# Moving two normalisations from GpSimd to ScalarE at the end of a graph-attention layer

### What is the reference?

```python
hi = h @ W1_w[:384] + dep_emb @ W1_w[384:] + W1_b      # [:, :, None, :]
hj = h @ W2_w[:384] + dep_emb @ W2_w[384:] + W2_b      # [:, None, :, :]
A = softmax(where(adj != 0, sum(hi * hj, -1), -1e9), axis=2)
h_syn = relu((A @ h) @ gcn_w + gcn_b)
r = x + h_syn @ Wo_w + Wo_b
out = (r - mean(r)) / sqrt(var(r) + 1e-5)
```

### What was edited?

GpSimd's norms of tiles 3 and 5 become norms of ScalarE. Tile 3's statistics, which VectorE took with two instructions, are now taken as those of tiles 4 and 5 are: the residual add also sums the row, and ScalarE takes the sum of squares and the square root. The last tile's residual no longer goes to slot 3 of `res` but to a part of `h_sb` that is free by then, and so no longer waits for tile 3's norm; only its second half waits for that norm, because `rstd` and `mean_var` of slot 3 are written after it. GpSimd keeps the small `shift` operations. The order on ScalarE and VectorE in the tail is new.

```diff
--- before.py
+++ after.py
@@ -53,7 +53,8 @@
     ACT_NORMS = GROUPS * TILES - 2
     SQUARE = 32
     HALF = HID // 2
-    SUMMED = 2
+    FIRST_SUMMED = GROUPS * TILES // 2 - 1
+    SUMMED = 3
     YW = HID + 2
 
     ctx = ExitStack()
@@ -106,6 +107,8 @@
         products = sb("products", [P, HID])
         z_last = sb("z_last", [P, KC, TOK])
         h_sb = sb("h_sb", [P, KC, TOK])
+
+        last_res = h_sb[:, 0, 0:HID]
         z_sb = (h_sb, z_last)
         h_hi = [sb(f"h_hi{g}", [P, KC, TOK], F32R) for g in range(GROUPS)]
         h_lo = [sb(f"h_lo{g}", [P, KC, TOK], F32R) for g in range(GROUPS)]
@@ -242,7 +245,6 @@
             sem("half_out_done"), sem("half_res_ready"), sem("half_stats_ready"))
         shift_ready = sem("shift_ready")
         norm_done = sem("norm_done")
-        pool_norm_done = sem("pool_norm_done")
         last_norm_done = sem("last_norm_done")
 
         type_cols_zeroed, type_col_ready = sem("type_cols_zeroed"), sem("type_col_ready")
@@ -332,10 +334,8 @@
                 if t == 0 and g == GROUPS - 1:
                     greatest = greatest_type(sp)
 
-                if n in (TILES - 1, TILES + 1):
-                    sp.wait_ge(pool_norm_done, 1 if g == 0 else 2)
-                elif n < ACT_NORMS:
-                    sp.wait_ge(norm_done, min(n + 1, TILES))
+                if n < ACT_NORMS:
+                    sp.wait_ge(norm_done, n + 1)
                 else:
                     sp.wait_ge(last_norm_done, n - ACT_NORMS + 1)
                 o = slice(0, HID if n < GROUPS * TILES - 1 else HID // 2)
@@ -394,11 +394,7 @@
                 pool.wait_ge(xn_in[g], 16)
                 for t in range(TILES):
                     bias_tile(g, t)
-            def pool_norm(g, t):
-                nc.gpsimd.tensor_scalar(normed[g][:, t, :], res[:, t, :], mean_var[:, t, 0:1], rstd[:, t:t + 1],
-                                        ALU.subtract, ALU.mult).then_inc(pool_norm_done, 1)
-
-            for n in range(TILES):
+            for n in range(FIRST_SUMMED):
                 pool.wait_ge(aggr_ready, n + 1)
                 nc.gpsimd.tensor_scalar(var_eps[:, n:n + 1], mean_var[:, n, 1:2], LN_EPS, None,
                                         ALU.add).then_inc(var_ready, 1)
@@ -406,17 +402,14 @@
                 nc.gpsimd.tensor_tensor(rstd[:, n:n + 1], var_eps[:, n:n + 1], minus_half[:, n:n + 1],
                                         ALU.pow).then_inc(rstd_ready, 1)
                 pool.wait_ge(rstd_ready, n + 1)
-                if n < TILES - 1:
-                    nc.gpsimd.tensor_scalar(shift[:, n:n + 1], mean_var[:, n, 0:1], rstd[:, n:n + 1], -1.0, ALU.mult,
-                                            ALU.mult).then_inc(shift_ready, 1)
-                else:
-                    pool_norm(0, n)
-
-            pool.wait_ge(last_rstd_ready, 1)
-            nc.gpsimd.tensor_scalar(shift[:, 0:1], mean_var[:, 0, 0:1], rstd[:, 0:1], -1.0, ALU.mult,
-                                    ALU.mult).then_inc(last_shift_ready, 1)
-            pool.wait_ge(last_rstd_ready, 2)
-            pool_norm(GROUPS - 1, 1)
+                nc.gpsimd.tensor_scalar(shift[:, n:n + 1], mean_var[:, n, 0:1], rstd[:, n:n + 1], -1.0, ALU.mult,
+                                        ALU.mult).then_inc(shift_ready, 1)
+
+            for n in range(FIRST_SUMMED, ACT_NORMS):
+                t = n % TILES
+                pool.wait_ge(last_rstd_ready, n - FIRST_SUMMED + 1)
+                nc.gpsimd.tensor_scalar(shift[:, t:t + 1], mean_var[:, t, 0:1], rstd[:, t:t + 1], -1.0, ALU.mult,
+                                        ALU.mult).then_inc(last_shift_ready, 1)
 
             def part():
                 for g in range(GROUPS):
@@ -499,27 +492,27 @@
 
             def norm_tile(n):
                 g, t = divmod(n, TILES)
-                if n < TILES:
+                if n < FIRST_SUMMED:
                     act.wait_ge(shift_ready, n + 1)
                 else:
-                    act.wait_ge(last_shift_ready, n - TILES + 1)
+                    act.wait_ge(last_shift_ready, n - FIRST_SUMMED + 1)
                 nc.scalar.activation(normed[g][:, t, :], res[:, t, :], ACT.Identity, bias=shift[:, t:t + 1],
                                      scale=rstd[:, t:t + 1]).then_inc(norm_done, 1)
 
             def summed_deviation(n):
 
-                t = n % TILES
-                act.wait_ge(first_mean_ready, t + 1)
+                t, i = n % TILES, n - FIRST_SUMMED
+                act.wait_ge(first_mean_ready, i + 1)
                 nc.scalar.activation(products[:], res[:, t, :], ACT.Square, bias=mean_var[:, t, 0:1], scale=-1.0,
-                                     accum_out=square_sum[:, t:t + 1]).then_inc(square_sum_ready, 1)
-                act.wait_ge(square_sum_ready, t + 1)
+                                     accum_out=square_sum[:, i:i + 1]).then_inc(square_sum_ready, 1)
+                act.wait_ge(square_sum_ready, i + 1)
                 act.wait_ge(eps_ready, 1)
-                nc.scalar.activation(std[:, t:t + 1], square_sum[:, t:t + 1], ACT.Sqrt, bias=eps[:, 0:1],
+                nc.scalar.activation(std[:, t:t + 1], square_sum[:, i:i + 1], ACT.Sqrt, bias=eps[:, 0:1],
                                      scale=1.0 / HID).then_inc(std_ready, 1)
 
             def deviation(n):
                 t = n % TILES
-                act.wait_ge(last_mean_ready, n - TILES - SUMMED + 1)
+                act.wait_ge(last_mean_ready, n - FIRST_SUMMED - SUMMED + 1)
                 act.wait_ge(eps_ready, 1)
                 nc.scalar.activation(std[:, t:t + 1], mean_var[:, t, 1:2], ACT.Sqrt,
                                      bias=eps[:, 0:1]).then_inc(std_ready, 1)
@@ -549,13 +542,15 @@
             norm_tile(0)
             attnT_part(1)
             relu_part(1)
-            for n in range(1, TILES - 1):
+            for n in range(1, FIRST_SUMMED):
                 norm_tile(n)
-            for n in range(TILES, TILES + SUMMED):
+            for n in range(FIRST_SUMMED, FIRST_SUMMED + SUMMED):
                 summed_deviation(n)
-            norm_tile(TILES)
-            for n in range(TILES + SUMMED, GROUPS * TILES):
-                deviation(n)
+            norm_tile(FIRST_SUMMED)
+            norm_tile(FIRST_SUMMED + 1)
+            deviation(FIRST_SUMMED + SUMMED)
+            norm_tile(FIRST_SUMMED + 2)
+            deviation(FIRST_SUMMED + SUMMED + 1)
             act.wait_ge(last_norm_done, GROUPS * TILES - ACT_NORMS + 1)
             act.dma_start(out[GROUPS - 1, :, TILES - 1, HID // 2:HID],
                           normed[GROUPS - 1][:, TILES - 1, HID // 2:HID]).then_inc(stored, 16)
@@ -776,7 +771,7 @@
 
             def variance(n):
                 t = n % TILES
-                dve.wait_ge(std_ready, n - TILES + 1)
+                dve.wait_ge(std_ready, n - FIRST_SUMMED + 1)
                 nc.vector.reciprocal(rstd[:, t:t + 1], std[:, t:t + 1]).then_inc(last_rstd_ready, 1)
 
             def layer_norm(n):
@@ -793,7 +788,6 @@
             layer_norm(1)
             layer_norm(2)
             h_split(1)
-            layer_norm(3)
 
             def later_residual(n):
                 g, t = divmod(n, TILES)
@@ -814,12 +808,15 @@
                 g, t = divmod(n, TILES)
                 dve.wait_ge(out_done, n + 1)
                 dve.wait_ge(xb_ready, n + 1)
-                dve.wait_ge(norm_done, n - TILES + 1)
-                nc.vector.scalar_tensor_tensor(out=res[:, t, :], in0=last_out_ps[t], scalar=1.0, in1=xb[g][:, t, :],
+                if n >= TILES:
+                    dve.wait_ge(norm_done, n - TILES + 1)
+                i = n - FIRST_SUMMED
+                source = row_ps[:, t, 0:HID] if n < TILES else last_out_ps[t]
+                nc.vector.scalar_tensor_tensor(out=res[:, t, :], in0=source, scalar=1.0, in1=xb[g][:, t, :],
                                                op0=ALU.mult, op1=ALU.add,
-                                               accum_out=res_sum[:, t:t + 1]).then_inc(res_sum_ready, 1)
-                dve.wait_ge(res_sum_ready, t + 1)
-                nc.vector.tensor_scalar(mean_var[:, t, 0:1], res_sum[:, t:t + 1], 1.0 / HID, None,
+                                               accum_out=res_sum[:, i:i + 1]).then_inc(res_sum_ready, 1)
+                dve.wait_ge(res_sum_ready, i + 1)
+                nc.vector.tensor_scalar(mean_var[:, t, 0:1], res_sum[:, i:i + 1], 1.0 / HID, None,
                                         ALU.mult).then_inc(first_mean_ready, 1)
 
             def half_residual(n, h):
@@ -828,27 +825,29 @@
                 dve.wait_ge(half_out_done, h + 1)
                 if h == 0:
                     dve.wait_ge(xb_ready, n + 1)
-                    dve.wait_ge(pool_norm_done, 1)
                 source = row_ps[:, t, o] if h == 0 else col_ps[:, 0, 0:HALF]
-                nc.vector.tensor_tensor(res[:, t, o], source, xb[g][:, t, o], ALU.add).then_inc(half_res_ready, 1)
```

(22 more changed lines are left out.)

### Where does the old version spend its time?

One profiled execution on the slowest core, in us unless ns is written; L12 is line 12 of the kernel. 1 busy time (PEld: TensorE's weight loads), 2 busy tenths in 40 slices (PEclk: granted clock), 3 DMA queues, 4 the chain that ended last, 5 costly groups with the idle time before them and its releaser, 6 DMA issues.

```text
span 65.4 us, 1492 instructions; the slowest of 8 cores (64.4 to 65.4 us)
## 1 busy us (share of the span) xinstructions
PE 57.0 (87%) x556; PEld 52.1 (80%) x556; DVE 42.2 (65%) x128; ACT 31.6 (48%) x71; POOL 28.8 (44%) x40
## 2 busy tenths in 40 slices
PE   3999899999999999999999999999999999970000
PEld 3999689699998888898899899999978999960000
DVE  1050839999989700076398079999897999899100
ACT  0561233545099945413943593343994980971000
POOL 5525000675069996900069990001507803949000
PEclk9999999999999999999999999999999999999985
DMA  0898999999998965100000000000003006024550
GB/s 0 228 216 186 292 260 315 305 371 356 306 308 312 241 205 218 45 5 0 10 0 0 0 10 0 0 0 0 5 0 120 10 0 241 0 100 143 186 184 8
DMA packets 4535, 8.48 MB, mean 130 GB/s; under 512 B 621, under 2 KB 3502, under 8 KB 4526
## 3 DMA queue, kind: packets, MB, share of 16 engines
q1 hardware_dynamic: 4016, 7.83, 38.2%
q10 hardware_dynamic: 510, 0.53, 3.0%
HBM read 6.79 MB, written 1.57 MB: 128 GB/s over the span
## 4 chain that ended last, share of the span: by engine, by line
PE 66%; DVE 11%; DMA 11%; SPq 3%; issue 1%; DVEq 0%
DMA w2T_sb<-in_w21T_dram 11%; PE row_ps L952 9%; PE row_ps L954 9%; PE row_ps L953 9%; PE front_ps L1060 5%; PE row_ps L977 4%; PE front_ps L1094 3%; PE front_ps L952 3%; PE row_ps L982 3%; PE front_ps L954 3%; PE front_ps L953 3%; PE row_ps L1114 3%; DVE xT_lo L623 2%; PE row_ps L973 2%; SPq L314 2%; PE front_ps L1132 2%
## 5 line engine op out<-in xcount | busy, mean ns | idle before, releaser
L385 POOL TENSOR_TENSOR xb<-xb,wo_b_sb 128x384 f32<-128x384 f32 x8 | 8.0, 1039 | 6.2 <-DVE attn L687 5.6
L372 POOL TENSOR_TENSOR gcn_lo<-gcn_sb,gcn_hi 128x384 fp32r<-128x384 f32 x3 | 3.1, 1047 | 6.7 <-ACT gcn_hi L450 6.7
L403 POOL TENSOR_SCALAR var_eps<-mean_var 128x1 f32<-128x1 f32 x4 | 0.9, 224 | 11.3 <-DVE mean_var L775 11.3
L443 ACT ACTIVATE y_sb<-row_ps 128x386 f32<-128x386 f32 x8 | 3.6, 491 | 4.7 <-PE row_ps L954 3.7
L959 PE MATMUL front_ps<-ones 128*128 128x128 f32 x20 | 4.5, 419 | 1.0 <-DVE ones L583 1.0
L959 PEld LDWEIGHTS front_ps<-ones 128*128 128x128 f32 x20 | 4.3, 328 | 1.0 <-DVE ones L583 1.0
L377 POOL TENSOR_TENSOR xT_lo<-xT_sb,xT_hi 128x512 fp32r<-128x512 f32 x3 | 3.8, 1302 | 3.0 <-ACT xT_hi L461 3.0
L742 DVE TENSOR_TENSOR h_lo<-h_sb,h_hi 128x512 fp32r<-128x512 f32 x6 | 4.7, 804 | 0.1
L477 ACT ACTIVATE expd<-masked,neg_max 128x64 f32<-128x64 f32 x8 | 2.7, 342 | 4.0 <-DVE neg_max L675 3.9
L952 PE MATMUL row_ps<-gcn_hi,xT_hi 128*128 128x386 f32 x12 | 4.2, 349 | 0.0
L953 PE MATMUL row_ps<-gcn_lo,xT_hi 128*128 128x386 f32 x12 | 4.1, 338 | 0.0
(11 more groups left out here) (164 smaller groups left out, 170.9 us busy)
## 6 DMA issues: line engine op xcount, KB each, us to landing
xb<-in_xn_dram SPq DMA_DIRECT2D x2, 768.0 KB, 14.9
out_dram<-normed SPq DMA_DIRECT2D x7, 192.0 KB, 2.0
xT_sb<-in_xT_dram SPq DMA_DIRECT2D x3, 256.0 KB, 8.1
xT_sb<-in_xT_dram SPq DMA_DIRECT2D x1, 768.0 KB, 10.1
w1T_sb<-in_w21T_dram SPq DMA_DIRECT2D x3, 192.0 KB, 5.1
gcn_sb<-in_gcn_w_dram SPq DMA_DIRECT2D x3, 192.0 KB, 7.4
normed<-in_w2n_dram SPq DMA_DIRECT2D x1, 576.0 KB, 8.3
wo_sb<-in_wo_w_dram SPq DMA_DIRECT2D x1, 576.0 KB, 11.8
```

The costliest lines, as they stand in the source:

```text
L372: nc.gpsimd.tensor_tensor(gcn_lo[:, k, 0:HID], gcn_sb[:, k, :], gcn_hi[:, k, 0:HID].bitcast(F32), ALU.subtract).then_inc(gcn_lo_ready, 1)
L385: nc.gpsimd.tensor_tensor(xb[g][:, t, :], xb[g][:, t, :], wo_b_sb[:], ALU.add).then_inc(xb_ready, 1)
L443: nc.scalar.activation(y_sb[g][:, t, :], row_ps[:, t, 0:YW], ACT.Identity).then_inc(y_ready, 1)
```

### How long did it take before?

| what | before |
|---|---|
| median of 3 runs | 67.47 us (67.21 to 67.59) |
| the profiled execution | 67.19 us, span of its slowest core (core 6) 65.4 us |
| spans of the cores | 64.4 to 65.4 us, granted TensorE clock 0.970 to 0.984 |
| busy on core 6 | PE 87%, DVE 65%, ACT 48%, POOL 44% |
| last matmul on core 6 | starts at 58.14 us, 0.27 us |
| ScalarE's waits from 53 us on | 1.83 us before its first square, 0.43 us before tile 4's norm, 0.68 us before its last square root |
| one operation there | ScalarE norm 0.71 us, square 0.62 us, square root 0.29 us; GpSimd norm 1.67 us |

### What happened to the run time?

Change in run time: -1.2%.

The changed kernel is faster in the comparison with the kernel before: its time is 0.9884 of the time before, 95% interval 0.9849 to 0.9919, which is 66.7 us on 67.47, or 0.8 us less. The profiled execution took 66.35 us (67.19 before), and its spans are 63.3 to 64.5 us where they were 64.4 to 65.4.

A forecast was written before the change was run, and what follows sets the result against it. The tail was taken as bound by TensorE, then VectorE's chain, then the stores; an earlier last issue and landing at 63.4 to 64.0 instead of 64.9 us, gain taken as 1.0, gave 66.45 us, range 65.95 to 67.1.

The forecast's parts named there:

- Main cause: Tail stores: GpSimd's norm of tile 5 ends at 60.36 us, after tile 6's at 60.01, delaying SyncE's in-order stores.
- The paths that were said to stay: Tail: TensorE's last matmul, ending at 58.4 us, and VectorE's chain to the last tile's norm, ending at 60.78, stay.
- the room that was forecast: ScalarE in the tail: 2.3 us more work against 2.9 us of waits; tile 5's norm ends before the root at 59.50.
- A late square root: ScalarE's tail: if the chain of three squares slips by 0.8 us, the end moves to about 67.9 us; slower: chance 0.05.
- The step that missed: SyncE's stores in the tail start at 59.3, 60.05 and 60.5 us; the last issue is ScalarE's at 60.81.
- the 0.93 us of tile 6's store: SyncE in the kernel before: tile 6's store starts at 60.76 us and takes 0.93 us beside ScalarE's issue.
- The step whose reason was wrong: Last store: lands 2.6 us after ScalarE's issue, at 63.4 us, or at 64.0 if it takes the 3.2 of before.
- the 1.0 that was forecast: End of the kernel: the last landing comes 0.9 to 1.5 us before 64.9; 1.0 us taken as the gain.

### Why was the prediction right, and where its steps missed?

**Main cause, as forecast.** The kernel's end is set by the last stores, behind TensorE and VectorE, and tile 5's norm on GpSimd held them up: it ended after tile 6's norm, and SyncE issues the stores in the order of the tiles. On ScalarE the norm ends 1.2 us earlier (59.16 against 60.36 us on one core). The changed kernel took 0.988 times the time before (0.985 to 0.992). With only tile 5's norm put back on GpSimd it took 1.006 times (1.003 to 1.009), so the new order on VectorE and ScalarE gives nothing by itself. With everything of the change kept, but SyncE's last three stores held until VectorE's last half norm was written, it took 1.000 times (0.997 to 1.003), although GpSimd was as free as after the change. These held stores went out 0.18 us later than in the kernel before, so that run alone leaves room for a small gain from elsewhere. A second pair of runs leaves less: with the code of an unused second pass taken out of both kernels no instruction fetch stands among the last stores of either, VectorE's part is the same length to 0.05 us, and the change is still worth 0.9 us.

**Early stores were needed, but not enough by themselves.** In the kernel before, with both norms still on GpSimd, tile 5's store was given to ScalarE's queue. SyncE's last issue then started at 0.41 us after the start of the last norm instead of 1.13, and the kernel took 1.004 times the time before (0.997 to 1.010). On four cores the last store landed at 3.1 to 3.5 us, earlier than on any core before (4.07 to 4.87). On the other four a fetch of instructions stood in the way of the last issue and of the landing, which came at 4.6 to 5.1 us, and the slowest core sets the time.

**The paths that were said to stay, stayed.** VectorE's chain from TensorE's last whole tile to the last norm is 3.65 us before and 3.70 after. ScalarE's queue had the room that was forecast: tile 5's norm was expected to end at 59.3 us and ended at 59.16, and the last square root was not delayed; ScalarE was idle for 0.43 us ahead of it. A late square root, named as the strongest way to a slower kernel, did not come about.

**The step that missed: the times of SyncE's issues.** The prediction had tiles 5, 6 and 7's first half issued at 59.3, 60.05 and 60.5 us, each as it became ready, and ScalarE's issue last. Measured were 60.07, 60.83 and 61.30 on the core that the forecast was made for, and SyncE was still the last to issue on four of the eight cores, this one among them. What was overlooked are instruction fetches on the DMA engines. An issue of a store that meets one can last until the fetch has ended: tile 4's store took 1.02 us on this core and ended 0.38 us after a 16 KB fetch, tile 5's 0.71 us and ended 0.14 us after an 8 KB one. The same holds for a row of the kernel before: the prediction put the 0.93 us of tile 6's store beside ScalarE's issue, but that issue ended 0.15 us after an 8 KB fetch, and without the unused code it took 0.43 us, with ScalarE's issue still beside it. With that code left out of the changed kernel the three stores are issued 0.83 and 0.08 us before and 0.41 us after the start of the last norm on every core; by the forecast they were to be at -0.8, -0.06 and 0.4.

SyncE also loads a flag between the stores of tiles 3 and 4, so that tile 4's store goes out 0.6 us after it could. This is not what made the later stores late: they kept the forecast times with the flag load in place once the fetches were gone. With the load moved behind the last store, tile 4's store started 0.6 us earlier, took 1.4 to 1.7 us beside the 16 KB fetch on four cores, and SyncE's last issue came at 1.04 us, not 0.64.

**The step whose reason was wrong: the landing.** The last store before took 3.2 us to land, ScalarE's 2.6, and the prediction carried these over as the times that a store takes. In fact the 3.2 us held a wait: an 8 KB packet of instructions took one of the 16 DMA engines for 1.32 us, and that engine's shares of SyncE's last two stores, 16 packets, went out behind it, until 1.2 us after the other engines were done. After the change the landing took 2.2 us, and on this core that fetch began only when the stores were out. Without the fetches the kernel before lands its last store 3.40 us after the start of the last norm, not 4.15, and the changed one at 2.44, not 3.00. Of these 0.96 us, 0.43 are the earlier last issue (0.70 for 1.13) and 0.53 a shorter landing, 1.74 us instead of 2.27. In the kernel before 480 KB of other stores are issued in the 0.86 us ahead of the last one, in the changed kernel 288 KB. That the shorter landing comes from this is likely, but no run separates it.

**How the sum came out near.** On core 6 the last landing moved by 1.46 us, from 64.99 to 63.53; 0.44 us of it is the earlier issue and 1.02 the shorter landing. The forecast was 0.9 to 1.5 with 1.0 taken, made up of an issue 0.9 us earlier and a landing up to 0.6 shorter. The total on this core lay in the range, its parts did not: one came to half and the other to more than all that was allowed for it, and that they made up for each other was luck. As a median of the cores the last landing, counted from the start of the last norm, moved by 1.15 us. The longest span fell by 0.9 us, from core 6's 65.4 to core 2's 64.5, and the measured time by 0.8, a little under the forecast. Free of fetches, the change is worth 0.96 us from the start of the last norm to the last landing (3.40 less 2.44) and 0.9 us of the time (66.5 against 65.6 us), close to the 1.0 that was forecast.

**Where part of the gain went.** The time is that of the slowest of 8 cores. The median core fell from 65.2 to 64.0 us, but the 90th percentile of the cores only from 65.8 to 65.5, and over all 20 executions the medians of the time are the same, 67.59 and 67.58 us. So over all executions the change by itself gained nothing in the time of the slowest core. Leaving out the code of the unused pass narrowed the changed kernel's cores from 63.3 to 65.5 us to 62.9 to 63.7, and it took 0.968 times the time of the kernel before (0.961 to 0.975), where it had taken 0.988 with that code. The kernel before took 0.982 times (0.978 to 0.986) without it. So the fetches among the last stores take the gain back on single cores. Code, branches and fetches went together in these runs, but the last norm of the changed kernel starts no earlier without the code (60.43 us against 60.45, medians of the cores) and the span ends 0.4 us behind the last landing in both, so what got shorter is the stretch of the last stores.

The Trainium skill, Runtime: NRT & Kernel Launch, section Instruction fetch mechanics, says that a taken branch whose target isn't in the current two-page window forces a DMA fetch of the target page. The runs fit this without proving it: with the branches at the end and the code behind them both gone, one fetch is left of four from 50 us on. The page also calls the cost of crossing a block mostly hidden. At these last stores the cost of fetches was not hidden: each of 8 KB took 0.3 to 1.9 us of one DMA engine, and leaving the code out was worth 1.8% of the time of the kernel before.

**What stays open.** Which engine asks for each fetch, and when. The first of the two 8 KB fetches began 0.1 to 0.4 us behind the end of GpSimd's last operation before, and 1.5 us behind it after the change, which looked like GpSimd's; but with a late 128x1 operation on GpSimd, which ended 0.25 us after the start of the last norm, it began at 2.0 us or later. Open too is which issues a 16 KB fetch holds. In the changed kernel it held tile 4's store on five cores, the four even ones among them, and in the kernel before on none, though the fetch was under way on all eight. With the flag load moved it gave issues of 1.4 to 1.7 us on the four even cores and 0.33 on the odd ones.

### What carries over to other kernels?

Look at which norm or copy is ready last among those whose stores share one in-order queue: a producer that is off the critical path still delays every store behind its own. At the end of a kernel, read the landing of the last store against the bulk of the data; if one DMA engine in 16 goes on alone, look for an instruction fetch ahead of it. Code that is branched over at the end is worth leaving out where it can be: here that gave 1.8% of the kernel before. With 8 cores, compare the spread of their spans as well as their median, because a saving on the typical core (1.2 us here) is lost if one core of eight meets a collision.

### What did the runs show of the hardware?

- An issue of a store takes 0.33 us alone and 0.43 to 0.45 right behind another one, but up to 1.67 us when an instruction fetch is under way; it then mostly ends 0.12 to 0.17 us after a fetch of 8 KB and 0.38 us after one of 16 KB. Issues of 0.33 to 0.39 us beside a running fetch occur too, as on all eight cores of the kernel before beside the 16 KB one.
- A fetch of 8 KB takes from 0.3 to 1.9 us of one DMA engine beside stores, and one engine's share of a store, 8 packets, can wait behind it: on all eight cores of the kernel before, and up to 1.2 us behind the other engines.
- A GpSimd operation of 128x384 that ran 0.49 us into VectorE's last norm made its two halves take 0.88 us together, not 0.67. One that ended 0.25 us into it did not, and VectorE's norm of 128x384 took 0.48 us both wholly inside such an operation and with GpSimd idle.
